# Last image of a two-layer attention and convolution kernel: bands in two parts over three engines, shifted k by DMA, last store in two pieces

**Profiler page.** One profiled execution on the slowest core, in us unless ns is written; L12 is line 12 of the kernel. 1 busy time (PEld: TensorE's weight loads), 2 busy tenths in 40 slices (PEclk: granted clock), 3 DMA queues, 4 the chain that ended last, 5 costly groups with the idle time before them and its releaser, 6 DMA issues.

```text
span 461.9 us, 8425 instructions
## 1 busy us (share of the span) xinstructions
PE 433.9 (94%) x3388; PEld 185.0 (40%) x3388; DVE 296.7 (64%) x713; ACT 211.1 (46%) x417; POOL 25.2 (5%) x37
## 2 busy tenths in 40 slices
PE   5897888899999999999999999999999999599995
PEld 2243334533453344434462346225622453136331
DVE  6788782758585868487758866795677157812321
ACT  1043574466546545455635554654485444340100
POOL 1000000100010001000100010001000000000000
PEclk9999999999999999999999999999999999889998
DMA  8900970678259924993298528962178114401354
GB/s 209 251 7 1 207 159 20 149 152 187 53 132 220 208 53 111 231 194 93 81 221 193 135 82 178 223 149 78 23 163 184 52 32 92 92 13 35 66 116 92
DMA packets 53202, 56.98 MB, mean 123 GB/s; under 512 B 6134, under 2 KB 42892, under 8 KB 52236
## 3 DMA queue, kind: packets, MB, share of 16 engines
q1 hardware_dynamic: 53164, 56.46, 54.4%
HBM read 17.95 MB, written 16.78 MB: 75 GB/s over the span
## 4 chain that ended last, share of the span: by engine, by line
PE 79%; DVE 9%; ACT 4%; DMA 3%; issue 2%; SPq 1%; POOL 0%; ACTq 0%; POOLq 0%
PE conv_ps L447 35%; PE wide L513 13%; PE mats L533 7%; PE wide L566 5%; PE wide L499 3%; PE mats L539 2%; PE conv_ps L462 2%; PE mats L550 2%; DVE band L870 2%; PE wide L523 2%; PE conv_ps L634 2%; DVE x L750 1%; DMA qk<-qk 1%; ACT raw L1102 1%; DMA band<-band 1%
## 5 line engine op out<-in xcount | busy, mean ns | idle before, releaser
L447 PE MATMUL conv_ps<-band,conv_w 128*64 128x512 f32 x768 | 182.9, 603 | 1.5 <-DVE x L750 1.4
L447 PEld LDWEIGHTS conv_ps<-band,conv_w 128*64 128x64 f32 x768 | 47.7, 135 | 89.1 <-issue 77.5
L750 DVE SCALAR_TENSOR_TENSOR x<-conv_ps,x 128x512 f32<-128x512 f32 x64 | 44.0, 687 | 59.3 <-PE conv_ps L447 58.7
L1102 ACT ACTIVATE raw<-raw,neg_max 128x512 f32<-128x512 f32 x64 | 45.5, 713 | 55.4 <-DVE neg_max L939 50.6
L1035 ACT ACTIVATE band<-x,neg_mr,rstd 64x2048 f32<-64x2048 f32 (+1 forms) x29 | 62.5, 2156 | 15.5 <-issue 7.3
L513 PE MATMUL wide<-band,weight_sb 128*64 128x462 f32 (+1 forms) x192 | 59.5, 776 | 5.0 <-DVE band L870 3.8
L1118 ACT ACTIVATE x<-wide,mean_x 128x512 f32<-128x512 f32 x64 | 38.8, 688 | 28.7 <-PE wide L566 28.6
L857 DVE TENSOR_SCALAR_CACHE_REDUCE raw<-wide 128x512 f32<-128x512 f32 x64 | 40.4, 687 | 8.1 <-PE wide L499 7.8
L776 DVE BATCH_NORM_STATS2 bn<-xin 128x6 f32<-128x512 f32 x64 | 39.2, 675 | 2.8 <-DMA xin<-x 2.8
L905 DVE BATCH_NORM_STATS2 bn<-x 128x6 f32<-128x512 f32 x64 | 39.3, 680 | 2.1 <-ACT x L1118 1.7
L924 DVE STREAM_TRANSPOSE raw<-raw 128x1024 f32<-128x1024 f32 x32 | 39.5, 1234 | 0.1
(11 more groups left out here) (103 smaller groups left out, 356.9 us busy)
## 6 DMA issues: line engine op xcount, KB each, us to landing
out<-x SPq DMA_DIRECT2D x128, 128.0 KB, 2.5
xin<-x SPq DMA_DIRECT2D x28, 512.0 KB, 8.9
band<-band SPq DMA_DIRECT2D x28, 260.0 KB, 3.7
band<-band SPq DMA_DIRECT2D x28, 243.8 KB, 3.8
kT<-kT SPq DMA_DIRECT2D x14, 196.0 KB
kT<-kT_ends SPq DMA_DIRECT2D x14, 196.0 KB
xin<-x SPq DMA_DIRECT2D x8, 192.0 KB, 4.4
weight_sb<-weights SPq DMA_DIRECT2D x1, 816.5 KB, 7.7
```

The costliest lines, as they stand in the source:

```text
L447: mm = nc.tensor.matmul(conv_ps[64 * h:64 * h + 64, c % CONV_BANKS, :], conv_w[slot][:, h, kw, :], band[slot][h][:, PPC * c:PPC * (c + 1), ...
L750: V.scalar_tensor_tensor(y, conv_ps[:, c % CONV_BANKS, :].rearrange("p (g w) -> p g w", w=W), 0.0, y, ALU.max, ALU.add).then_inc(y_out, 1)
L1102: A.activation(logits[:, n, i], logits[:, n, i], ACT.Exp, bias=neg_max[:, i:i + 1], accum_out=part[:, i, n:n + 1]).then_inc(exp_done, 1)
```

**Starting point.**

| What | Value |
|---|---|
| median of three executions | 464.24 us |
| the profiled execution's own time | 463.69 us |
| its span in the trace | 461.9 us |
| TensorE (PE) busy | 433.9 us, 94% |
| VectorE (DVE) busy | 296.7 us, 64% |
| ScalarE (ACT) busy | 211.1 us, 46% |
| mean granted TensorE clock, share of full | 0.989 |
| L447, one unit of the 3x3 convolution (4 of its matmuls), back to back | 0.86 us |
| L1035 ScalarE normalise, 64x4096 elements, at 388.29 us | 3.81 us |
| L771 VectorE normalise, 64x4096 elements, at 388.94 us | 2.42 us |
| L870 VectorE shifted copy, 32x3968 elements, twice | 4.40 us each |
| L513 strided convolution (24 matmuls) of image 7, and of image 6 | 8.36 us, 7.30 us |
| L327 store, 4 DMA issues, 128 KB each | 1.85 us of the issuing queue, 2.5 us from issue to landing |
| `band<-band` DMA, 260 KB | 3.7 us from issue to landing |
| last convolution chunk finished by VectorE (L750) | 456.56 to 457.25 us |
| ScalarE idle ahead of spreading image 6's kernel (L1045 at 386.33 us) | 4.20 us |

**Computes.**

```python
x = x + _L0_conv_ref(_gn(x), w_phi, w_theta, w_g, w_mask)   # softmaxes, att = g1 . phi1, att . theta, 1x1 mask
x = x + _L1_conv_ref(_gn(x), w_qk, weight, temperature)
...
def _L1_conv_ref(x, w_qk, weight, temperature):
    qk = lax.conv_general_dilated(x, w_qk, (3, 3), 'VALID')            # stride 3
    q, k = jnp.split(qk, 2, axis=1)                                    # each L2-normalised over its image
    # q padded by 2 on each side; 5x5 shifts:
    # attn[:, :, i, j] = einsum("bchw,bdhw->bdc", q_pad[i:i+H2, j:j+W2], k)
    ak = lax.conv_general_dilated(attn, weight, (1, 1), 'VALID')       # 3x3 per image, then L2-normalised
    kern = weight[None] + ak * temperature
    return relu(conv3x3(x, kern, padding=1))                           # one kernel per image
```

**Patch.** The last image's bands are normalised in two parts like those of the other images: part 0 (pairs 0 to 15) in step 7, part 1 in step 8. ScalarE normalises the lower band; VectorE the upper one. Of the shifted rows, part 0 goes by DMA entirely; in part 1 VectorE copies one quarter (32x1920 elements), ScalarE another (and one row pair) and DMA the two others. The matmuls that shift k, the copies after them and the identity's margins are removed; `shift_k` (eight DMAs) is called for the last image too. Stores of the image in convolution are reordered behind it. The 24 units of image 6 are distributed anew between the steps of image 7. The last store is split: all rows but the last chunk's are sent one chunk earlier, the last chunk's through two queues, SyncE's and ScalarE's.

```diff
+        def store_end(queue, h):
+
+            b, g = B - 1, PAIRS - PPC
+            queue.wait_ge(y_out, CONV_BANKS + per(b, CHUNKS, CHUNKS))
+            for r in range(PARITIES):
+                p0 = (h * PARITIES + r) * C
+                queue.dma_start(out_view[b, h, r, :, g:], x1[b % 3][p0:p0 + C, g:]
+                                ).then_inc(stored[b % 3][STORES - 1], 16)
...
             def store(b, n):
                 g0, g1 = n * PAIRS // STORES, (n + 1) * PAIRS // STORES
-                sp.wait_ge(y_out, CONV_BANKS + per(b, CHUNKS, (n + 1) * CHUNKS // STORES))
+                whole = b < B - 1 or n < STORES - 1
+                if not whole:
+                    g1 -= PPC
+                    sp.wait_ge(y_out, CONV_BANKS + per(b, CHUNKS, CHUNKS - 1))
+                else:
+                    sp.wait_ge(y_out, CONV_BANKS + per(b, CHUNKS, (n + 1) * CHUNKS // STORES))
...
+                if not whole:
+                    store_end(sp, 0)
...
                 elif kern:
-                    sp.wait_ge(band_own[0], per(k, 2, 1))
-                    sp.dma_start(band[1 - slot][0][96:128, 0:PAIRS - 1], band[1 - slot][0][0:32, 1:PAIRS]
-                                 ).then_inc(band_halo, 16)
+                    b0, b1 = band[1 - slot]
+                    sp.wait_ge(band_own[1], per(k, 2, 2))
+                    sp.dma_start(b1[32:64, BAND_CUT - 1:PAIRS - 1], b1[64:96, BAND_CUT:PAIRS]).then_inc(band_halo, 16)
+                    sp.wait_ge(band_own[0], per(k, 2, 2))
+                    sp.dma_start(b0[96:128, BAND_CUT - 1:PAIRS - 1], b0[0:32, BAND_CUT:PAIRS]).then_inc(band_halo, 16)
                 if conv:
                     store(c, 0)
+                    if first:
+                        store(c, 1)
+                if kern:
+                    q_halos(k)
+                    shift_k(k)
+                if conv and not first:
                     store(c, 1)
-                if kern:
-                    q_halos(k)
-                if kern and first:
-                    shift_k(k)
...
-                if ahead:
+                if first:
                     halos(t, slot, ((0, 0),))
                 if conv:
                     store(c, 3)
-                if ahead:
+                if first:
                     halos(t, slot, ((0, 1),))
...
                 else:
-                    pe.wait_ge(band_halo, per(b, 160, 16))
+                    pe.wait_ge(band_halo, per(b, 160, 112))
                     for h in range(HALVES):
-                        pe.wait_ge(band_own[h], per(b, 2, 1))
+                        pe.wait_ge(band_own[h], per(b, 2, 2))
                         pe.wait_ge(band_copied[h], 1)
-
-            def move_k(j, bank):
-
-                src = kT[:, HALO] if j in (1, 3) else kT_ends[:, int(j > HALO)]
-                a = CONST_AT["ident"][0] + HALO - j
-                nc.tensor.matmul(wide[0:QP, bank, 0:2 * QB * C], const_sb[0:QP, a:a + QP],
-                                 src.rearrange("p h n c -> p (h n c)"), start=True, stop=True).then_inc(k_moved, 1)
...
                 if kern and not first:
-                    fill(10)
+                    fill(7)
                     pe.wait_ge(x1_out, per(k, CHUNKS, CHUNKS))
                     strided_conv(k, 1 - slot)
-                    fill(1)
+                    fill(2)
                     pe.wait_ge(qk_out, per(k, 2, 2))
                     turn(k, (0, 1), range(QB))
-                    fill(1)
-                    pe.wait_ge(k_turned, per(k, 2, 1))
-                    move_k(1, 3)
-                    fill(2)
-                    pe.wait_ge(turned_out, per(k, 2, 1))
-                    move_k(3, 0)
-                    pe.wait_ge(k_turned, per(k, 2, 2))
-                    move_k(0, 1)
-                    pe.wait_ge(k_moved_out, 1)
-                    move_k(4, 3)
-                    fill(1)
+                    fill(4)
                     pe.wait_ge(q_halo, per(k, 32, 32))
...
+                    fill(3)
                     pe.wait_ge(turned_out, per(k, 2, 2))
-                    pe.wait_ge(k_moved_out, 4)
+                    pe.wait_ge(k_shifted, per(k, 128, 128))
                     correlate()
...
-            def normalise_band(b, slot):
-
-                V.tensor_scalar(band[slot][1][64:128, :, 1:1 + W], x1[b % 3][64:128], mean[1][64:128],
+            def normalise_band(b, slot, part):
+
+                g0, g1 = ((0, BAND_CUT), (BAND_CUT, PAIRS))[part]
+                V.tensor_scalar(band[slot][1][64:128, g0:g1, 1:1 + W], x1[b % 3][64:128, g0:g1], mean[1][64:128],
                                 rstd[1][64:128], ALU.subtract, ALU.mult).then_inc(band_own[1], 1)
...
-                    normalise_band(k, 1 - slot)
+                    normalise_band(k, 1 - slot, 1)
                     finish(0)
-                    copy_rows(bd[1][0:32, 1:PAIRS, 1:1 + W], xs[96:128, 0:PAIRS - 1], 96)
+                    V.tensor_scalar(band[1 - slot][1][0:32, BAND_CUT + 1:PAIRS, 1:1 + W],
+                                    x1[k % 3][96:128, BAND_CUT:PAIRS - 1], mean[1][96:128],
+                                    rstd[1][96:128], ALU.subtract, ALU.mult).then_inc(band_copied[1], 1)
                     finish(1)
-                    copy_rows(bd[1][32:64, 0:PAIRS - 1, 1:1 + W], xs[64:96, 1:PAIRS], 64)
-                    copy_rows(bd[0][96:128, PAIRS - 1:PAIRS, 1:1 + W], xs[64:96, 0:1], 64
-                              ).then_inc(band_copied[1], 1)
                     finish(2)
                     finish(3)
-                    moved(1, 1)
-                    moved(2, 3)
-                    moved(3, 0)
-                    moved(4, 4)
-                    finish(4)
...
+                    finish(4)
                     finish(5)
...
                 if kern:
                     spread_kernel(k, 1 - slot)
+                if first and not ahead:
+                    normalise_band(t, slot, 0)
                 finish(7)
...
                 if kern:
-                    normalise_band(k, 1 - slot, ((1, 0), (1, 1)) if first else ((2, 0),))
+                    normalise_band(k, 1 - slot, ((1, 0), (1, 1)) if first else ((1, 0),))
                 if kern and not first:
-                    for dst, rows in ((band[1 - slot][0][64:96, 1:PAIRS, 1:1 + W], x1[k % 3][32:64, 0:PAIRS - 1]),
+                    for dst, rows in ((band[1 - slot][0][64:96, BAND_CUT + 1:PAIRS, 1:1 + W],
+                                       x1[k % 3][32:64, BAND_CUT:PAIRS - 1]),
                                       (band[1 - slot][1][0:32, 0:1, 1:1 + W], x1[k % 3][32:64, PAIRS - 1:PAIRS])):
                         ins = A.activation(dst, rows, ACT.Identity, bias=neg_mr[32:64], scale=rstd[1][32:64])
                     ins.then_inc(band_copied[0], 1)
...
+                if not (first or kern):
+                    store_end(act, 1)
                 if kern:
                     square_kernel(k)
-                if ahead:
+                if first:
                     normalise_band(t, slot, ((0, 0),))
```

More of the change, by code:

```diff
@@ L64 @@
 RUNS = (((0, QH // 2 + 1, 1), (2, QH // 2, 0)), ((0, QH // 2 + 1, 0), (1, QH // 2, 1)))
-CONSTS = (("left", 2), ("ident", P), ("right", 2), ("blocks", 64), ("own_block", 4), ("average", P), ("ones", P), ("fold", HALVES * C), ("qk_of", 2),
+CONSTS = (("ident", P), ("blocks", 64), ("own_block", 4), ("average", P), ("ones", P), ("fold", HALVES * C), ("qk_of", 2),
           ("same_out", K * C),
@@ L236, in build @@
         band_copied = [sem(f"band_copied{h}") for h in range(HALVES)]
-        k_moved = sem("k_moved")
-        k_moved_out = sem("k_moved_out")
         qk_bank = sem("qk_bank")
@@ L388, in step @@
                 elif kern:
-                    sp.wait_ge(band_own[0], per(k, 2, 1))
-                    sp.dma_start(band[1 - slot][0][96:128, 0:PAIRS - 1], band[1 - slot][0][0:32, 1:PAIRS]
-                                 ).then_inc(band_halo, 16)
+                    b0, b1 = band[1 - slot]
[3 more added lines that the diff above has]
+                    sp.dma_start(b0[96:128, BAND_CUT - 1:PAIRS - 1], b0[0:32, BAND_CUT:PAIRS]).then_inc(band_halo, 16)
                 if conv:
                     store(c, 0)
-                    store(c, 1)
+                    if first:
+                        store(c, 1)
                 if kern:
                     q_halos(k)
-                if kern and first:
                     shift_k(k)
+                if conv and not first:
+                    store(c, 1)
                 if t + 2 < B:
@@ L412, in step @@
                         for n in range(STORES):
-                            sp.wait_ge(stored[s][n], 64 * ((B - s + 2) // 3))
+                            ends = 64 if s == (B - 1) % 3 and n == STORES - 1 else 0
+                            sp.wait_ge(stored[s][n], 64 * ((B - s + 2) // 3) + ends)
             run_steps(setup, step)
@@ L1029, in normalise_band @@
                 for part, h in pieces:
```

(3 more changed lines are left out.)

**Outcome.** The edit saved 1.3% of the run time.

The changed kernel takes 458.79 us (median of four executions, 457.5 to 460.61) against 465.06 us of the kernel before, run beside it on the same chip (463.91 to 465.9): a ratio of 0.9872, 95% interval 0.9834 to 0.991. Run again later, it took 458.79 us (457.44 to 459.34) with a ratio of 0.9834 (0.9807 to 0.9862).

A forecast was written before the change was run, and what follows sets the result against it. TensorE bounds the kernel, idle where the change acts only for the last image's bands. Terms: 1.2 + 3.4 - 1.4 = 3.2 us, plus 1.2 at the end, 4.4, and 0.3 from the strided convolution: 459.5 us, range 457.3 to 462.0.

The forecast's parts named there:

- the term for shifting k alone: Last image's k shifted by DMA: frees 3.4 us of matmuls in TensorE's chain, costs a wait of about 1.4 us.
- The mis-sized term: Wait for shifted k after TensorE's fill: 5.7 us to issue eight DMAs, 2 to 3 to land, about 1.4 us.
- The bands: Ahead of image 7's strided convolution: SyncE's queue ends them near 398 us, TensorE waits about 4, 1.2 of 5.2 won.
- The end: From VectorE's last instruction to the span's end, 4.65 us: half the issues (0.9) and fewer bytes give 1.2 us.
- a shorter stop: Strided convolution of the last image: less waiting before it may give back some of its 8.36 us, say 0.3.
- The way to the other side: Stores and halos fill the queue: bands at 402, 2.6 us lost, k 4 us late, about 466.5 us; slower 0.04.

**Why the prediction was right, and the term that was mis-sized.**

The main cause of the gain is that the last image's k is shifted by DMA, in a time that other work of TensorE covers. The eight matmuls that did the shift lay in TensorE's chain with 3.40 us, and with them put back alone the kernel took 462.79 us in place of 458.79, and 3.7 us more between the strided convolution and the correlation. In this account the end of the kernel has 1.05 us and the earlier bands, in two parts, 1.1 us.

The shift and the bands aren't independent. The bands alone made whole again cost 3.7 us too (461.26 us), and the bands' share is only 1.1 because three of the 24 convolution units of image 6, 2.58 us, were taken out of the wait for the bands and laid behind it, where they hide the way of k. With the three laid ahead of the bands again, TensorE waited 2.35 us for k. From these numbers the DMA shift without the earlier bands would be worth about 3.40 less 2.35, 1.05 us; that is an estimate, and neither part was tried alone on the kernel before.

- The forecast was 459.5 us, 457.3 to 462.0; measured were 458.79 us. From the matmuls that place image 6's 3x3 kernel to the end of the span, the trace shows 6.1 us less (5.6 in a second execution), the forecast said 4.7. The gain was foreseen 0.9 to 1.4 us too small, and the term for shifting k alone was 1.6 too small (2.0 told, 3.6 measured); the others differ by 0.2 or less each in the first trace.
- The mis-sized term is the wait for k that the DMA shift would bring. It was put at 1.4 us: 5.7 us to issue eight DMAs, 2 to 3 to land. The issues took 5.78 us, as told, but the last DMA lands 1.33 us after its issue has ended (seen where k is waited for). From the start of k's transposes that makes 8.7 us, an estimate, and TensorE came to the correlation after 9.1. So k was there about 0.4 us ahead, and the wait was 0, a miss of 1.8 us. The landing accounts for about 1.2 of it (1.33 in place of the middle of 2 to 3). The rest lies in two terms that the forecast used without stating them, when the first of the eight is issued (1.5 us after the transposes begin) and how long TensorE needs to the correlation (9.1): with a landing of 2.5 us these would have given 0.6 us of wait. The nearest landings in the trace before were of larger transfers, 2.5 us for 128 KB and 3.7 for 260, and they count from the issue's start; the last DMA of k carries 24.5 KB, and counted so it lands after 2.12 us.
- The bands were told right: TensorE would arrive with seven units in place of ten, the bands would be ended by SyncE's queue and not by an engine, and of 5.2 us of idle time 1.2 would be won. Measured are 4.30 us of idle, 0.9 less, and a start of the strided convolution that is 1.1 us sooner once the three moved units are allowed for. Part of the fit is luck, as two errors nearly cancel: the nine issues took 5.6 us in place of 4.85, but the landing (3.88 us) runs from the start of the last issue and not, as told, from its end, 0.6 us later. What ended the wait was tried directly: with image 5's last store issued behind the halo DMAs, four issues of 1.84 us in all, the bands came 2.0 us sooner and the kernel took 456.62 us. With the bands made whole again, the strided convolution started 3.7 us later and the kernel took 461.26 us. So the bands in two parts, with the shorter copy of VectorE, came 3.7 us sooner, where the queue took over as the limit, and 2.6 of these were spent by taking three units of work out of the wait.
- The end was put at 1.2 us, 0.9 for half of the issues and 0.3 for fewer bytes, and measured 1.05; with the store whole again it was 1.2 more. The issues gave nearly all of the 1.05: from the end of the last issue to the end of the span it is 2.7 us after and 2.8 before. The Trainium skill (DMA: Bandwidth & Descriptors, "Issuing engines are not separate DMA queues") says that issuing from several engines saves only the time to initiate, usually small beside the transfer. This trace agrees on what is saved: two issues of 0.79 us on SyncE's queue and two of 0.87 on ScalarE's at the same time, for four in 1.85. One issue is small beside its transfer here too (0.59 us, and 3.88 to land), but in a row they add up: nine took 5.6 us ahead of the bands, and 1.84 us of them kept the bands back by 2.0.
- The strided convolution was expected to gain 0.3 us from a shorter stop. It took 8.36 us before and 7.89 in the first trace of the changed kernel, but 8.51 in the second. That term can't be counted either way for a wait of 4.3 us. It is real where the wait is shorter still: with waits of 1.70 us (the three units ahead of the bands again) and 2.28 us (the store behind the halo DMAs) it took 7.33 both times.

The way to the other side, bands at 402 us and k late by 4, did not come: the bands were there 12.6 us after the placing, at 398.5 us on the clock of the trace before, and k was not late; the DMA of the bands took 3.88 us to land against 3.7 for its like before. The time given for that way, 466.5 us, is 0.3 above its own terms: 464.24 and 2.6 for the bands and 0.6 for k, less 1.2 at the end, make 466.2.

**What to carry to other kernels.**

When a wait is shortened on the engine that ends it, look at once for what ends it next, and count a queue's issues as work of an engine: here nine issues in a row, 0.3 to 1.1 us each, and the landing of the last one were the new limit, and one store moved behind the issues that TensorE waits for was worth 2 us at no cost. The order of issues on a shared queue should follow who is waited for. Independent work (here convolution units) that hides one wait is taken from another, so that moving it pays only what the second wait had to spare: 2.58 us moved, 2.35 came back. The worth of two parts that share such work can't be told apart by taking out one of them. Where executions differ by more than the effect, read every trace from an instruction just ahead of the change.

**What the runs showed of the hardware that was not expected.**

TensorE's clock after a stop. The views by windows (TensorE's busy time first, then weight loads, VectorE, ScalarE, GpSimd, the granted clock, DMA share, GB/s) over the strided convolution of the kernel before, ahead of which TensorE had waited 3.80 us:

```profile
402.00:405.00 3.00, 2.85 (x8) 1.09 (x10) 0.69 (x1) 0.00 (x0) 0.00 (x0) 0.50 0.02 5
405.00:411.00 6.00, 6.00 (x22) 1.77 (x18) 0.00 (x0) 1.13 (x6) 0.00 (x0) 0.80 0.00 0
```

of the second execution of the changed kernel, which had waited 4.28 us:

```profile
397.00:401.00 4.00, 3.30 (x10) 1.29 (x12) 0.00 (x0) 0.00 (x0) 0.00 (x0) 0.50 0.49 122
401.00:406.00 5.00, 5.00 (x18) 1.54 (x16) 0.00 (x0) 0.67 (x3) 0.00 (x0) 0.73 0.00 0
```

and of the changed kernel with image 5's last store issued behind the halo DMAs, which had waited 2.28 us:

```profile
398.00:402.00 4.00, 3.54 (x12) 1.10 (x14) 0.00 (x0) 0.00 (x0) 0.00 (x0) 1.00 0.93 234
402.00:406.00 4.00, 4.00 (x16) 1.18 (x14) 0.00 (x0) 0.84 (x5) 0.00 (x0) 1.00 0.02 6
```

A granted clock of 0.50 is 1.2 GHz of 2.4: after these stops of 3.80 and 4.28 us the first matmuls ran at half speed, after the one of 2.28 us, and one of 1.70 us where ten units stood ahead, at full speed, and the same 24 matmuls took 8.36, 8.51, 7.33 and 7.33 us. So shortening the wait by 2.0 us brought 2.6. How long the half speed lasted differed: in windows of 1 us it was 0.50 from 402 to 407 us before, from 397 to 403 in the second execution of the changed kernel, but only from 401 to 404 in its first, after 4.30 us of wait, where the matmuls took 7.89 us. What decided that was not tried. The Trainium skill (TensorE: Matmul & The Clock Gate, "What's actually happening") tells of these two levels and that idleness brings the lower one; the trace agrees.

VectorE's copies to other partitions. The normalisation of 64x4096 elements onto the same partitions takes 2.42 us, 0.59 ns per column, but the same operation from partitions 96 to 127 into 0 to 31 takes 4.40 us for 32x3968, 1.11 ns per column, and 2.27 us for 32x1920. Why a shifted copy costs nearly twice as much per column was not tried; the two also differ in the number of partitions, 64 and 32.

The clock early in the run. In three of the eight traces of this study (the changed kernel's first, the one with k on TensorE, the one with the store behind the halos) the mean granted clock from 40 to 50 us was 0.69 to 0.71, in the one with the whole store 0.83, in the others 1.00. The placing of image 6's kernel came at 387.8 to 388.8 us in the first three and at 385.0 to 385.8 in the others. What brings the lower clock on in that first stage was not tried. It went with two to four us of time, and it came with kernels whose code in that stage is the same.
